# One transpose for both probability halves, one sine product, and later value products in a two-layer transformer kernel

### What does this kernel compute?

```python
q = _rope(_layernorm(q, q_norm_w, q_norm_b), cos, sin)
k = _rope(_layernorm(k, k_norm_w, k_norm_b), cos, sin)
...
scores = jnp.einsum('bhqd,bhkd->bhqk', q, k) / math.sqrt(D)
scores = jnp.where(causal[None, None], scores, -jnp.inf)
attn = jax.nn.softmax(scores, axis=-1)
out = jnp.einsum('bhqk,bhkd->bhqd', attn, v)
```

### What was edited?

The two halves of a head's probabilities now stand side by side in `ph`, one DMA transposes both after the low half is written, and `PT` is addressed accordingly. The two half-width sine products become one operation that reads the accumulator with its halves swapped. `PV_AHEAD` goes from 1 to 0: in TensorE's order a head's value products stand one step later, and DVE's gating of a finished group of four heads moves with them.

```diff
--- before.py
+++ after.py
@@ -157,7 +157,7 @@
 }
 
 NHEADS = NT * HQ
-S_AHEAD, EXP_AHEAD, LO_AHEAD, PV_AHEAD = 4, 3, 2, 1
+S_AHEAD, EXP_AHEAD, LO_AHEAD, PV_AHEAD = 4, 3, 2, 0
 TILE_AT = {"stats": 2, "norm": 2, "rstd": 2}
 
 
@@ -366,9 +366,9 @@
         qT = r.take(HQ * P).bitcast(F16).rearrange("p (v h t) -> p v h t", v=2, h=HQ)
         pr = two(T)
         ph_words = r.take(2 * T)
-        ph = ph_words.bitcast(F16).rearrange("p (b v n) -> p b v n", b=2, v=2)
+        ph = ph_words.bitcast(F16).rearrange("p (b n) -> p b n", b=2)
         PT_words = r.take(3 * T)
-        PT = PT_words.bitcast(F16).rearrange("p (b v j t) -> p b v j t", b=3, v=2, j=NT)
+        PT = PT_words.bitcast(F16).rearrange("p (b j t) -> p b j t", b=3, j=2 * NT)
         neg_w = r.take(P).rearrange("p (qk d) -> p qk d", qk=2)
         q_ss, q_tt, q_rs = two(4), two(4), two(4)
         og_words = og.rearrange("p e d -> p (e d)")
@@ -397,7 +397,7 @@
         even_rope = lambda r_no: by_head(tb[:, 512:1024] if r_no < 8 else g_row[:, 0, :])
         late_rope = lambda r_no, s: rope_t[:, s] if s or r_no % 2 else even_rope(r_no)
         rope_of = lambda r_no, s: by_head(early_rope[2 * r_no + s]) if r_no < 3 else late_rope(r_no, s)
-        early_halves = [ph[:, b, v, 0:512] for b in range(2) for v in range(2)]
+        early_halves = [ph[:, b, v * T:v * T + 512] for b in range(2) for v in range(2)]
         early_halves += [PT_words[:, a:a + 256].bitcast(F16) for a in (1024, 1280)]
         late_halves = [route_words[:, 0:256].bitcast(F16), dtb_words[:, 0:256].bitcast(F16)]
         half_of = lambda r_no: early_halves[2 * r_no:2 * r_no + 2] if r_no < 3 else late_halves
@@ -507,7 +507,7 @@
             eng.wait_ge(qk_turned[slot_of(r_no)], 32 * uses_of(r_no))
 
         def p_landed(eng, n):
-            eng.wait_ge(p_turned[n % 3], 32 * (n // 3 + 1))
+            eng.wait_ge(p_turned[n % 3], 16 * (n // 3 + 1))
 
         def ffn_part(n):
             w, k, half = n // 4, n // 2 % 2, n % 2
@@ -587,9 +587,8 @@
                     sp.wait_ge(pv_done, n - 2)
                 elif n == 1:
                     turned(sp, 2)
-                for v, ready in enumerate((p_hi, p_lo)):
-                    sp.wait_ge(ready, n + 1)
-                    sp.dma_start_transpose(PT[:, b, v, 0:i + 1, :], ph[:, n % 2, v, 0:keys(n)]).then_inc(p_turned[b], 16)
+                sp.wait_ge(p_lo, n + 1)
+                sp.dma_start_transpose(PT[:, b, 0:2 * (i + 1), :], ph[:, n % 2, 0:2 * keys(n)]).then_inc(p_turned[b], 16)
 
             def turn_qk(work):
                 _, i, c = work
@@ -858,7 +857,7 @@
                 p_landed(pe, n)
                 for j in range(i + 1):
                     for a, b in PAIRS:
-                        last = mm(ps, v[:, j, a, g * DH:(g + 1) * DH], PT[:, n % 3, b, j, :],
+                        last = mm(ps, v[:, j, a, g * DH:(g + 1) * DH], PT[:, n % 3, b * (i + 1) + j, :],
                                   j == 0 and (a, b) == PAIRS[0], j == i and (a, b) == PAIRS[-1])
                 last.then_inc(pv_done, 1)
 
@@ -1116,7 +1115,7 @@
                 eng.wait_ge(rinv_ready, n + 1)
                 if n >= 2:
                     p_landed(eng, n - 2)
-                ac(ph[:, n % 2, 0, 0:keys(n)], pr[:, n % 2, 0:keys(n)], ACT.Copy,
+                ac(ph[:, n % 2, 0:keys(n)], pr[:, n % 2, 0:keys(n)], ACT.Copy,
                    scale=rinv[:, n % 4:n % 4 + 1]).then_inc(p_hi, 1)
 
             def beside_act(work):
@@ -1539,8 +1538,8 @@
 
             def split_lo(n):
                 eng.wait_ge(p_hi, n + 1)
-                stt(ph[:, n % 2, 1, 0:keys(n)], pr[:, n % 2, 0:keys(n)], rinv[:, n % 4:n % 4 + 1],
-                    ph[:, n % 2, 0, 0:keys(n)], ALU.mult, ALU.subtract).then_inc(p_lo, 1)
+                stt(ph[:, n % 2, keys(n):2 * keys(n)], pr[:, n % 2, 0:keys(n)], rinv[:, n % 4:n % 4 + 1],
+                    ph[:, n % 2, 0:keys(n)], ALU.mult, ALU.subtract).then_inc(p_lo, 1)
 
             def gated(i, g):
                 job = ("O", i, g)
@@ -1584,9 +1583,8 @@
                     eng.wait_ge(q_squared, r_no + 1)
                     landed(eng, job)
                     tt(t1, by_head(ps), table(rope_C[:, qk, :]), ALU.mult)
-                    tt(t2[:, :, 0:64], by_head(ps)[:, :, 64:128], table(rope_S[:, qk, 0:64]), ALU.mult)
-                    tt(t2[:, :, 64:128], by_head(ps)[:, :, 0:64], table(rope_S[:, qk, 64:128]),
-                       ALU.mult).then_inc(is_drained(job), 1)
+                    tt(t2.rearrange("p h (r d) -> p h r d", r=2), by_head(ps).rearrange("p h (r d) -> p h r d", r=2)[:, :, ::-1, :],
+                       table(rope_S[:, qk, :]).rearrange("p h (r d) -> p h r d", r=2), ALU.mult).then_inc(is_drained(job), 1)
                 elif kind == "shift":
                     r_no = rope_no[i, rest[0]]
                     b, qk = r_no % 2, int(rest[0] == "k")
@@ -1661,8 +1659,8 @@
             for n, works in steps:
                 if n is not None and live(n + LO_AHEAD):
                     split_lo(n + LO_AHEAD)
-                if live(n) and n % 4 == 3:
-                    gated(n // HQ, n % HQ // 4)
+                if n is not None and live(n - 1) and n % 4 == 0:
+                    gated((n - 1) // HQ, (n - 1) % HQ // 4)
                 for work in works.get("A", ()):
                     beside_dve(work)
                 if n is not None and live(n + EXP_AHEAD):
```

### Where does the old version spend its time?

The page is one execution under the profiler, slowest core; times in us unless marked ns, Lnnn a source line. Parts: engine busy times, 40 slices in busy tenths (PEclk is TensorE's granted clock), DMA queues, the critical chain, the costliest instruction groups (busy, mean ns, idle before and its releaser), DMA issues.

```text
span 826.6 us, 14996 instructions
## 1 busy us (share of the span) xinstructions
PE 685.2 (83%) x5108; PEld 489.1 (59%) x5108; DVE 592.0 (72%) x1266; ACT 437.8 (53%) x1187; POOL 310.4 (38%) x403
## 2 busy tenths in 40 slices
PE   4998998687964656857988988998989999999984
PEld 4546665547921435634755755765766676677663
DVE  4367798345745777566877877988888898897643
ACT  1472222114423656666567477577667677757611
POOL 3002676240066634543743642633633553230000
PEclk9897999687996787998998999999999999999997
DMA  9200340433536232223334454556565676768700
GB/s 349 93 0 0 104 178 1 125 115 118 168 103 185 42 81 69 60 58 67 74 81 82 84 100 85 96 114 100 110 113 116 122 116 143 123 123 141 147 7 7
DMA packets 223020, 82.69 MB, mean 100 GB/s; under 512 B 201217, under 2 KB 217701, under 8 KB 222944
## 3 DMA queue, kind: packets, MB, share of 16 engines
q1 hardware_dynamic: 221024, 78.63, 41.7%
q0 software_dynamic: 768, 2.06, 0.8%
q10 hardware_dynamic: 1152, 1.05, 0.4%
HBM read 29.30 MB, written 4.19 MB: 41 GB/s over the span
## 4 chain that ended last, share of the span: by engine, by line
PE 19%; DVE 16%; SPq 8%; DMA 8%; issue 6%; ACT 5%; POOL 4%; DVEq 0%; ACTq 0%; POOLq 0%
PE psum L631 19%; DMA arena<-arena 8%; SPq L592 5%; SPq L601 3%; DVE arena L1533 3%; DVE arena L1542 2%; ACT arena L1108 1%; POOL arena L1801 1%; ACT arena L1119 1%; DVE arena L1598 1%; DVE arena L1640 1%; DVE arena L1587 1%; DVE arena L1588 1%; POOL dtb L1826 1%; DVE arena L1586 1%
## 5 line engine op out<-in xcount | busy, mean ns | idle before, releaser
L631 PE MATMUL psum<-arena 128*128 128x128 f16 (+6 forms) x4600 | 630.9, 297 | 99.5 <-DMA arena<-arena 56.8
L631 PEld LDWEIGHTS psum<-arena 128*128 128x128 f16 (+1 forms) x4600 | 428.1, 125 | 271.8 <-issue 98.0
L1119 ACT ACTIVATE arena<-arena 128x128 f16<-128x128 f32 (+7 forms) x128 | 99.5, 777 | 142.2 <-DVE arena L1538 105.0
L1542 DVE SCALAR_TENSOR_TENSOR arena<-arena 128x128 f16<-128x128 f32 (+7 forms) x128 | 114.0, 891 | 50.0 <-ACT arena L1119 49.0
L1533 DVE TENSOR_REDUCE arena<-psum 128x1 f32<-128x128 f32 (+7 forms) x128 | 95.3, 745 | 14.8 <-PE psum L631 14.4
L1108 ACT ACTIVATE arena<-psum,arena 128x128 f32<-128x128 f32 (+7 forms) x128 | 93.9, 733 | 8.0 <-DVE arena L1533 7.9
L1164 ACT ACTIVATE arena<-psum 128x128 f32<-128x128 f32 x160 | 41.6, 276 | 9.5 <-PE psum L631 9.5
L1699 POOL TENSOR_TENSOR arena<-arena,half_neg 128x4 f32<-128x4 f32 x40 | 42.9, 1072 | 3.3
L1697 POOL TENSOR_SCALAR ln_t<-ln_mv 128x1 f32<-128x1 f32 x32 | 6.1, 190 | 101.3 <-DVE ln_mv L1245 99.7
L1821 POOL TENSOR_TENSOR arena<-arena 128x512 f32<-128x512 f32 x24 | 38.4, 1599 | 14.3 <-DVE arena L1588 14.0
L1826 POOL TENSOR_TENSOR dtb<-arena,route 128x512 f16<-128x512 f32 x21 | 24.4, 1163 | 51.1 <-ACT route L1172 51.1
(11 more groups left out here) (195 smaller groups left out, 852.0 us busy)
## 6 DMA issues: line engine op xcount, KB each, us to landing
arena<-in_W SPq DMA_DIRECT2D x16, 352.0 KB, 7.8
arena<-in_wqkv SPq DMA_DIRECT2D x20, 256.0 KB, 2.7
arena<-arena SPq DMA_TRANSPOSE x262, 2.5
arena<-in_wmod SPq DMA_DIRECT2D x2, 1536.0 KB, 12.2
arena<-in_W SPq DMA_DIRECT2D x8, 256.0 KB, 3.5
arena<-in_wo SPq DMA_DIRECT2D x1, 2048.0 KB, 8.8
arena<-in_W_in SPq DMA_DIRECT2D x1, 1156.0 KB, 11.8
x<-in_x SPq DMA_DIRECT2D x1, 1024.0 KB, 6.0
```

The costliest lines, as they stand in the source:

```text
L631: return nc.tensor.matmul(out, lhsT=lhsT, rhs=rhs, start=start, stop=stop)
L1119: ac(ph[:, n % 2, 0, 0:keys(n)], pr[:, n % 2, 0:keys(n)], ACT.Copy, scale=rinv[:, n % 4:n % 4 + 1]).then_inc(p_hi, 1)
L1542: stt(ph[:, n % 2, 1, 0:keys(n)], pr[:, n % 2, 0:keys(n)], rinv[:, n % 4:n % 4 + 1], ph[:, n % 2, 0, 0:keys(n)], ALU.mult, ALU.subtract).t ...
```

### How long did it take before?

| | before |
|---|---|
| time, median of 3 runs (lowest to highest) | 825.4 us (824.06 to 830.31) |
| the profiled execution: its own time, its span | 828.53 us, 826.6 us |
| busy share of the span: PE, DVE, ACT, POOL | 83%, 72%, 53%, 38% |
| mean granted TensorE clock | 0.924 |
| PE, DVE, ACT busy in 350 to 450 us | 78.41, 73.52, 64.75 us |
| PE, DVE, ACT busy in 450 to 550 us | 90.26, 82.90, 64.30 us |
| PE, DVE, ACT busy in 650 to 750 us | 95.85, 89.09, 70.09 us |

### What was expected?

The prediction took the sync engine's transpose issues to bound early attention; 19 us early, 6 us late and 1 us from the sine product sum to 26, of which 24 were taken off, giving 801 us, between 786 and 818 us.

### What happened to the run time?

Faster: a run takes 2.8% less time than it did.

| | before | after |
|---|---|---|
| time, median of four runs (lowest to highest) | 825.06 us (824.06 to 830.31) | 803.9 us (800.15 to 805.8) |
| ratio, 95% interval | | 0.9718 (0.9667 to 0.9769) |
| span of the profiled execution | 826.6 us | 801.2 us |
| mean granted TensorE clock | 0.924 | 0.936 |

The change makes the kernel 2.8% faster.

What follows compares the result with a forecast made beforehand.

Steps and rivals of the forecast that it cites:

- the step that was right: Attention up to 450 us: sync engine issues take 3.26 of 3.64 us per head; the merge removes one of 1.24 us.
- the later value products as part of the gain: Early attention: each transpose gets one more step before TensorE asks for it, sharing in some 19 us with the merge.
- the 25.7 us of TensorE's early waits for transposes: From 290 to 450 us, TensorE idle time ending with a transpose; two thirds to four fifths expected back.
- The early term: Attention from 290 to 450 us: merge and later value products together give back some 19 us.
- TensorE's 2.7 us a head: Early attention after the merge: TensorE's busy time per head sets the pace, plus its waits for VectorE.
- The late term: Attention from 450 to 750 us: some 6 us more, from 10.2 us of TensorE idle time ending with a transpose.
- a discount of 2: Whole kernel: some of the 26 us sum returns as other waits, so 24 us are taken off.
- the 1 us that the forecast put on the path: Sine product in 40 rotations: one 683 ns operation replaces two of 415 ns, saving 6 us of VectorE, about 1 on the path.
- The feared slowdown: Late tiles: merged transposes land later, 48 heads lose 0.7 us each, ending near 834 us; chance 0.08 for slower by over 1%.

### Why was the prediction right, and which steps of it were not?

**The main cause, and the step that was right.** The forecast said that the sync engine's issuing of DMA transposes limits the early tiles (a tile is 128 query tokens with 16 heads) and that one issue fewer per head frees it. It holds. Before, the issues of transposes add up to 438 us between the first at 259 us and the last at 783 us, and they filled 85 to 94% of the time in tiles 0 to 2; after, they add up to 279 us and fill 57 to 65% there. The merge alone took the kernel from 827.8 to 808.6 us (ratio 0.9751, interval 0.9714 to 0.9788), nearly the whole result of 0.9718. One additional small transpose per head in six of the eight tiles of the changed kernel brought it back to 822.4 us, against 826.8 for the kernel before in that series, and 28 query transposes left out of the kernel before gave 8.6 us. What changed each time is how long a head's finished low half stood in line until the sync engine issued its transpose: in the mean of tiles 1 to 6 1.50 us before and 0.55 after, 1.54 with the additional transposes, and 0.78 with the 28 left out of the kernel before. So the step from 825.1 to 803.9 us, near the 801 forecast, comes from the number of transposes in the sync engine's order. The Trainium skill, page "DMA: Bandwidth & Descriptors", section "Anatomy of one DMA", puts a fixed cost of about 2 us on a transfer, told there for those that GpSimd issues; the transposes here, issued by the sync engine, agree in kind: none landed in under 2.2 us, and between 320 and 440 us the merged ones had nearly the median of the single ones from issue to landing (2.5 us against 2.4) with twice the data. In the last tile, at 2,048 columns against 1,024, the medians were 3.7 and 2.8 us.

**Wrong: the later value products as part of the gain.** `PV_AHEAD` at 0 puts a head's value products one step later in TensorE's order. The forecast credited this with a share of the 25.7 us of TensorE's early waits for transposes, since each transpose gets one more step to land. With that part alone the kernel took 829.0 us against 827.8 (ratio 1.0016, interval 0.9993 to 1.0039): nothing. TensorE's waits for transposes between 270 and 450 us did fall, from 32.1 to 12.9 us, but ScalarE's waits for transposes rose from 36.9 to 53.0 us and TensorE began to wait for ScalarE's exponential, 9.8 us. A value product that comes later also frees its transposed buffer later (the sync engine's waits for TensorE rose from 18.9 to 32.0 us), so the wait changed its place and nothing was gained. With the merge alone, the kernel was 19 us faster although 17.1 of the 32.1 us of TensorE's waits for transposes still stood. The two other parts took these to 0.9 us, and 17.1 us of waits for the exponential came in their place; what the later products are worth on top of the merge was not resolved, as the intervals of the merge alone and of the whole change overlap.

**Mis-sized: where the gain lies.** Forecast were 19 us up to 450 us and 6 us behind. By the starts of VectorE's low-half operation, one for each head, tiles 0 to 2 (which end at 445 us in the kernel before) gained 14.4 us, with 1.3 us ahead of them, and tiles 3 to 7 gained 8.2 us, with 1.5 us behind the last. The early term was too high because TensorE's 2.7 us a head does not set the pace once the sync engine is free: tile 1 still takes 50.8 us, 3.2 us a head, and TensorE's idle time between 290 and 450 us fell only from 40.1 to 33.1 us, as a new wait for the exponential (12.6 us) and somewhat longer ones for the gating (9.3 to 10.9 us) and the sine product (5.0 to 6.8 us) took the place of the transposes. The late term was too low because it was read from TensorE's waits for transposes alone. Tiles 3 and 4 had 0.86 and 0.87 of their time in issues and gained 3.1 and 2.4 us, and a low half there stood in line for 1.4 and 1.3 us before and 0.7 and 0.4 after. Two errors of opposite sign left the sum nearly right, which is luck: 25.4 us by the profiled executions and 21.2 by the medians, against 26 forecast before a discount of 2.

**Right: the sine product.** One operation takes 0.68 us where two took 0.83, as forecast, and VectorE's work fell from 592.0 to 584.2 us. Alone it gave 826.2 us against 827.8 (ratio 0.9991, interval 0.997 to 1.0012): at most 2.5 us, so the 1 us that the forecast put on the path was not resolved.

**The feared slowdown did not come.** The forecast's other side was that the merged transposes land later in the late tiles and hold up ScalarE there. They do land a little later: from the end of the high half to the landing of both halves it took 5.4 to 5.7 us in tiles 5 to 7 before and 5.8 to 5.9 after (in tile 1, 6.1 before and 4.6 after). But the longest time from issue to landing was 5.3 us both before and after; ScalarE's idle time that ended with a transpose, from 450 to 750 us, went from 10.9 to 12.3 us only, and tiles 5 to 7 gained 1.1, 0.7 and 0.9 us.

**Beyond the forecast, and what stays open.** The gain of a removed issue is not confined to stretches that the sync engine fills: one additional issue per head cost 3.6 us in tile 4, where issues then filled 84% of the time. By the traces this is queueing at the sync engine and not something further down in the DMA: in tile 4 the time in line went from 0.37 to 1.30 us and the time from issue to landing from 3.26 to 3.39. Only in tile 6 did the second grow as much as the first (by 0.36 against 0.41 us). The figure of one tile is rough: with only the sine product changed, which moved the whole time by nothing that was resolved, single tiles took up to 2 us more or less. Open is why an issue takes 1.2 us, and what one issue is worth: 0.15 us for each of the 128 that the merge removed, 0.19 for each of 96 added, 0.31 for each of 28 query transposes removed, with 0.17 to 0.45 as the interval of the last.

### What carries over to other kernels?

Add up the issue durations of the sync engine by stage and set them against the stage's length, as for a compute engine: the profile doesn't count them as busy, and here they filled 85 to 94% of the early tiles. A share below that is not yet free: look at how long finished data stand in line before their issue. Where they do, transposes that are ready at nearly the same time are worth merging, as here, even when that delays the first of them. Before an order is changed to hide a wait, follow the buffer that the later consumer holds: if its release feeds the wait, the wait may only move, as here. The transposes can't simply be spread over more issuers: by the Trainium skill, page "DMA: Bandwidth & Descriptors", section "DMA Transpose (X-bar)", two streams of DMA transposes in flight at once can corrupt each other's output; no run here shows it.

### What did the runs show of the hardware?

- The time that the sync engine takes to issue a transpose rises far less than its width: 1.24 us in the median for one half and 1.32 us for both; by tiles, merged ones took 1.26 us on average in tile 0 (256 columns) and 1.65 us in tile 7 (2,048 columns). A 128 x 128 one took 1.23 us.
- VectorE reads an accumulator with the halves of each head swapped at the same speed as in order: 680 ns for 128 x 512, against 683 ns for the cosine product of the same size in the kernel before.
